# An attention and expert kernel: who issues the rows of negated maxima, and when Q is rotated and the biases are made

### What does this kernel compute?

```python
def layer(x, ctx):                      # x: 8 x 256 x 128, ctx: 8 x 64 x 128
    x = x + xattn(layernorm(x), ctx, ctx)           # time-delay aggregation: rfft, top-k of 11 delays
    y = layernorm(x)
    h = y + mla_attention(rmsnorm(y, norm1_w))      # 16 heads of 8, latent of 64, rotary Q and K, causal
    return x + h + moe(rmsnorm(h, norm2_w))         # 4 experts, the best one for each token

def mla_attention(x, Wq, Wdkv, Wuk, Wuv, Wo, ln_g, ln_b):
    q = heads(x @ Wq.T)
    latent = layernorm(x @ Wdkv.T, ln_g, ln_b)
    k, v = heads(latent @ Wuk.T), heads(latent @ Wuv.T)
    scores = causal(rope(q) @ rope(k).T / sqrt(8))
    return merge(softmax(scores) @ v) @ Wo.T
```

### What does the change do?

The two DMAs of each half of the negated maxima are issued by SyncE, between its stacks, instead of by ScalarE; only the very first half stays on ScalarE. VectorE rotates Q of sequence i + 2 in unit 3 ahead of the choice steps, the reciprocal and the normalisation of that unit, not behind them. The biases of sequence i + 3 are made in unit 5 instead of unit 1, and ScalarE's scaled and normed features of it move from unit 2 to units 6 and 7.

```diff
--- before.py
+++ after.py
@@ -388,9 +388,14 @@
             stack(sp, 0, 1, 0, 2)
             stack(sp, 1, 0)
             stack(sp, 1, 1)
-            for b in range(2, B):
-                stack(sp, b, 0)
-                stack(sp, b, 1)
+            for b in range(B):
+                m_row(sp, b, 1)
+                if has(b + 2):
+                    stack(sp, b + 2, 0)
+                if has(b + 1):
+                    m_row(sp, b + 1, 0)
+                if has(b + 2):
+                    stack(sp, b + 2, 1)
 
             pad(sp)
             sp.wait_ge(slots_ok, 3)
@@ -519,7 +524,6 @@
                         features_back(act, i + 2)
                     if u == 1 and has(i):
                         negate(act, i, 1)
-                        m_row(act, i, 1)
                     if u == 1 and has(i - 1) and has(i):
 
                         b = i - 1
@@ -537,9 +541,6 @@
                         latent_back(act, i + 2)
                     if u == 2 and has(i) and has(i + 1):
                         values_back(act, i + 1, 1 - par)
-                    if u == 2 and has(i + 3):
-                        scaled(act, i + 3)
-                        normed(act, i + 3)
                     if u == 3 and has(i) and has(i + 2):
                         high_half(act, i + 2, 0, q_sum, q_hi)
                     if falls(i, u, -1, 3):
@@ -550,7 +551,12 @@
                         high_half(act, i + 2, 1, k_sum, k_hi)
                     if u == 6 and has(i + 1):
                         negate(act, i + 1, 0)
-                        m_row(act, i + 1, 0)
+                        if not has(i):
+                            m_row(act, 0, 0)
+                    if u == 6 and has(i + 3):
+                        scaled(act, i + 3)
+                    if u == 7 and has(i + 3):
+                        normed(act, i + 3)
                     if u == (7 if has(i) else 1) and has(i - 1):
                         b = i - 1
                         act.wait_ge(x2_ok, b + 1)
@@ -1341,12 +1347,13 @@
                             normalize(dve, i - 1, c)
                     if u == 0 and has(i + 3):
                         token_stats(dve, i + 3)
-                    if u == 1 and has(i + 3):
+                    if u == 5 and has(i + 3):
                         token_biases(dve, i + 3)
                     if u == 2 and has(i) and has(i + 2):
                         latent_stats(dve, i + 2)
                     if u == 3 and has(i) and has(i + 2):
                         latent_normed(dve, i + 2)
+                        rotate(dve, i + 2, MISC, q_pe, q_tmp, q_sum)
                     if has(i - 1) and has(i) and 1 <= u <= 4:
 
                         if has(i - 2):
@@ -1355,8 +1362,6 @@
                         if has(i - 2) and 2 * u - 1 < CHOICES:
                             choose(dve, i - 2, 2 * u - 1)
                         normalize(dve, i - 1, u - 1)
-                    if u == 3 and has(i) and has(i + 2):
-                        rotate(dve, i + 2, MISC, q_pe, q_tmp, q_sum)
                     if u == 5 and has(i) and has(i + 2):
                         rotate(dve, i + 2, MISC, k_pe, k_tmp, k_sum)
                     if u == 5 and has(i - 1) and has(i):
```

### What does the profiler show before the change?

The page is one execution under the profiler, slowest core; times in us unless marked ns, Lnnn a source line. Parts: engine busy times, 40 slices in busy tenths (PEclk is TensorE's granted clock), DMA queues, the critical chain, the costliest instruction groups (busy, mean ns, idle before and its releaser), DMA issues. The chain is left out here.

```text
span 333.9 us, 6204 instructions
## 1 busy us (share of the span) xinstructions
PE 276.3 (83%) x1899; PEld 196.4 (59%) x1914; DVE 208.1 (62%) x547; ACT 121.9 (37%) x290; POOL 165.7 (50%) x341
## 2 busy tenths in 40 slices
PE   1648966967998998898799789989998984899893
PEld 1413464623766666676576566757666852499882
DVE  3867534574464974973974886695774675266551
ACT  1022105233435546446335435335435421243330
POOL 8588513123335327328327625625528365157665
PEclk9989976585899999999889979999999996999999
DMA  8910050211011011011012011001000015233320
GB/s 265 383 45 1 2 112 0 59 40 29 2 32 35 0 40 27 2 40 57 3 32 66 0 29 36 34 22 45 33 2 32 3 50 218 79 106 93 92 65 18
DMA packets 19167, 18.59 MB, mean 56 GB/s; under 512 B 2736, under 2 KB 16560, under 8 KB 19008
## 3 DMA queue, kind: packets, MB, share of 16 engines
q1 hardware_dynamic: 15504, 10.16, 10.9%
q10 hardware_dynamic: 2256, 4.90, 4.1%
q0 software_dynamic: 1376, 3.16, 2.8%
HBM read 8.77 MB, written 5.34 MB: 42 GB/s over the span
## 5 line engine op out<-in xcount | busy, mean ns | idle before, releaser
L626 POOL TENSOR_SCALAR_AFFINE_SELECT arena<-arena 128x256 f32<-128x256 f32 x128 | 52.5, 435 | 101.3 <-ACT arena L509 101.2
L788 PE MATMUL PS<-arena,vst 128*128 128x256 f32 x256 | 83.0, 407 | 2.5 <-POOL arena L626 2.5
L509 ACT ACTIVATE arena<-PS 128x768 f32<-128x768 f32 x64 | 51.8, 809 | 59.2 <-PE PS L774 59.0
L1168 DVE TENSOR_REDUCE mx<-PS 128x4 f32<-128x1024 f32 (+1 forms) x48 | 58.6, 1222 | 23.5 <-PE PS L809 22.6
L790 PEld LDWEIGHTS PS<-arena,vst 128*128 128x128 f32 x256 | 50.4, 197 | 7.4
L790 PE MATMUL PS<-arena,vst 128*128 128x128 f32 x256 | 50.6, 280 | 0.0
L788 PEld LDWEIGHTS PS<-arena,vst 128*128 128x128 f32 x256 | 40.5, 197 | 10.0 <-issue 5.0
L1154 DVE RECIPROCAL iv<-avs 64x128 f32<-64x128 f32 x32 | 30.1, 944 | 16.0 <-ACT avs L528 14.3
L1081 PE MATMUL PS<-second,vst 128*128 x152 | 31.7, 296 | 0.0
L744 POOL DMA_INDIRECT out<-vst,where x19 | 18.8, 991 | 14.4 <-DVE vst L1435 10.0
L774 PE MATMUL PS<-qs,ks 33*128 33x256 f16 (+1 forms) x256 | 22.2, 253 | 0.9 <-DMA qs<-mneg 0.9
(11 more groups left out here) (195 smaller groups left out, 465.2 us busy)
## 6 DMA issues: line engine op xcount, KB each, us to landing
vst<-sorted_rows SPq DMA_DIRECT2D x19, 128.5 KB, 2.0
qs<-parts SPq DMA_DIRECT2D x64, 32.0 KB
ks<-parts SPq DMA_DIRECT2D x60, 32.0 KB
sorted_rows<-blank SPq DMA_DIRECT2D x4, 385.5 KB, 3.8
w<-pack ACTq DMA_DIRECT2D x1, 1040.5 KB, 9.5
X<-x SPq DMA_DIRECT2D x4, 256.0 KB, 8.5
second<-pack ACTq DMA_DIRECT2D x4, 256.0 KB, 10.5
w<-pack ACTq DMA_DIRECT2D x1, 674.0 KB, 7.3
```

What stands on the lines that cost most here:

```text
L509: act.activation(probs[:, u % RING, :].rearrange("p (j c) -> p j c", j=2), EX[u % 2], ACT.Exp, scale=SCALE).then_inc(exp_ok, 1)
L626: pool.affine_select(out=blocks, in_=blocks, compare_op=ALU.is_ge, fill=0.0, base=0, pattern=[[0, 2], [1, P]], channel_multiplier=-1).then ...
L788: pe.matmul(out, vst[:, par, 0, h, :], probs[:, u % RING, (T + P) * j:(T + P) * j + T], start=(h % 8 == 0), stop=False, skip_group_check=True)
L1168: dve.tensor_reduce(mx[:, par, of_tile, 2 * slot:2 * slot + 2 * heads].rearrange("p (m j) -> p m j", j=2), max_banks(b, v).rearrange("p j ...
```

### How long did it take before?

| | |
|---|---|
| time, median of 3 runs | 338.72 us (338.64 to 338.9) |
| time of the profiled execution | 335.98 us |
| its span | 333.9 us |
| PE busy | 276.3 us (83%) |
| DVE busy | 208.1 us (62%) |
| POOL busy | 165.7 us (50%) |
| ACT busy | 121.9 us (37%) |
| mean granted TensorE clock | 0.926 |

### Faster or slower?

The edit saved 1.2% of the run time.

The changed kernel took 333.65 us (median, 333.07 to 334.21) against 338.68 us (337.92 to 338.9): a ratio of 0.9878 with a 95% interval of 0.9846 to 0.991, or 4.1 us of 338.7 by the ratio and 5.0 by the medians. The forecast was 8.8 us less.

What follows compares the result with a forecast made beforehand. The prediction took TensorE to set the pace in the attention steps and summed 6.1 + 2.2 + 1.5 - 1.0 = 8.8 us, all in line on TensorE. From 338.7 that gave 329.9 us, between 326.5 and 334.0.

Steps and rivals of the forecast that it cites:

- That TensorE sets the pace: In the attention steps TensorE was taken as the engine that sets the pace, with ScalarE and GpSimd mostly waiting for it.
- TensorE's wait for the rotation of Q: Unit 4: latents' turning needs the bank VectorE's Q rotation still reads; 6.1 us in five waits, nearly all counted as gain.
- What is given back: New waits of TensorE for row maxima, set against the gain: 1.0 us.
- The clock: Behind long waits TensorE's products ran slow, 1.06 us a pair instead of 0.60; 1.1 us lost in two steps, 2.2 us.
- The issue off ScalarE: Taking DMA issue off ScalarE frees its copies; bounded by the 3.4 us wait for the latent copy, taken as 1.5 us.
- The late biases: Leaving unit 1, where VectorE waited 12.5 us for GpSimd's power, they let reciprocals and maxima of units 1 to 3 start earlier.
- The danger named: SyncE delivering rows of maxima or the K stack late would end slower; chance of slower 0.04.
- twice the hold: A late-delivery hold of 1.8 us in each of five steps, gain cancelled, gives 338.9 us; twice that was given as 347.

### Why was the prediction right in direction and wrong in size?

The measured gain, 4.1 us by the ratio of 0.9878, comes from ScalarE's earlier copy of the weighted sums in seven steps, together with the biases that no longer stand ahead of VectorE's first reciprocal in two of them: with these parts, and the rotation of Q left where it was, the kernel took 335.22 us (ratio 0.9909). The rotation of Q, on which most of the forecast of 8.8 us rested, gave nothing that the runs can tell from zero. Moved ahead alone it left the kernel at 338.47 us against 338.41 (ratio 1.0002, 0.9959 to 1.0045). On top of the other parts it took the ratio from 0.9909 to 0.9878, with overlapping intervals, and the stretch of the 64 exponentials from 184.19 to 184.15 us.

- **That TensorE sets the pace: this step failed.** The prediction took TensorE's wait for the rotation of Q, 6.1 us in five steps, as time that an earlier rotation would give back nearly whole. The wait did go, to 0.3 us. But in units 2 to 5 it is VectorE that is full: before, in the 13.53 us from the exponential of unit 3 to that of unit 6 in step 3 it was busy for 11.64 us, and up to the end of its rotation of K it had one wait, of 0.57 us; TensorE was busy for 11.27 us at a lowered clock. The reciprocal and the normalisation that had stood ahead of the rotation now stand ahead of the row maxima of unit 3, and TensorE's wait for maxima rose from 0.8 to 6.4 us. With these maxima put first as well, the wait moved on to the output products behind the rotation of K (7.7 us), and the kernel took 336.3 us. Less work helped: with 0.75 us off the reciprocal of unit 3 in seven steps, 120 of its 128 columns left out, the changed kernel went from 333.65 to 327.38 us.
- **What is given back: seen, and mis-sized.** The prediction named the wait for maxima as what might come, said that the earlier start of the reciprocals would keep it small, and took 1.0 us for it. It was 5.6 us (6.4 less 0.8). This one term is 4.6 us too small, and the forecast gain was 3.8 us too large by the medians.
- **The clock: half right.** The prediction took 2.2 us for two slow stretches behind the long waits. One went, in step 3 (granted clock 0.87 from unit 3 to unit 6 before, 1.00 after); the one of step 4 stayed, with a wait of 1.70 us for maxima where one of 1.83 us for the rotation had been. That the waits' length alone does not decide is seen with the rotation put back in the changed kernel: there a wait of 1.94 us in step 3 was followed by no slow stretch, and one of 1.77 us in step 4 by one. What does decide stays open. A slow stretch costs some 1.3 to 1.4 us, not the 1.1 us estimated: in step 5 unit 5 took 5.41 us with ScalarE issuing the rows in the changed kernel, where there was one, and 4.05 in the changed kernel, where there was none.
- **The issue off ScalarE: right, and larger than said.** The prediction took 1.5 us from TensorE's wait for the latent copy, which fell from 3.4 to 1.4 us. The exponential of unit 2 came 0.33 to 0.40 us sooner after that of unit 1 in steps 1 to 5, because the copy of the weighted sums no longer stood behind two DMA issues of 1.19 us together. In steps 6 and 7 it came 0.76 us sooner, of which each kept 0.4 us at its end: 2.7 us in all. Alone SyncE's issue gained only 1.0 us by the ratio (0.9969): in steps 3 and 4 the first reciprocal still waited for the biases, 6.4 us into step 3 instead of 4.6.
- **The late biases: right in kind.** They free the first reciprocals of steps 3 and 4, but they gained only together with SyncE's issue. In step 3 the first reciprocal then began 1.8 us earlier, and not all of that arrived: VectorE then stood 0.65 us in each of the two steps for GpSimd's power for the latents, and the maxima of unit 3 began 0.57 us earlier in step 3. SyncE's issue with late biases and features, the rotation left where it was, gave 0.9909 (335.22 us), three quarters of the gain by the ratios and all of it in the stretch of the exponentials. With ScalarE issuing, late biases, late features and the early rotation made the kernel slower, 340.28 us, with a slow stretch of the clock in steps 3, 4 and 5.
- **The danger named, SyncE's rows coming late behind its stacks, did not show.** TensorE had no wait on the rows of maxima among its waits from 95 us on, and with ScalarE issuing them again the kernel was slower. The 347 us given for twice the hold is a slip: 18 us on 329.9 are 347.9.

The sum with what was measured: 5.8 us less wait for the rotation, 5.6 us more for maxima, 2.7 us from the copies, one slow stretch of 1.3 us, in all 4.2 us less, beside 3.7 us in the stretch of the exponentials and 4.1 us by the timed ratio. What is not split further is why the late biases and features, always moved together, gain in steps 3 and 4 only with SyncE's issue. The traces show GpSimd's power for the features later there: it began 5.05 us into step 3 before, 5.57 in the changed kernel and 6.07 with ScalarE issuing. Behind it VectorE waits for the latents' power, 0.65 us in the changed kernel and 1.00 with ScalarE issuing, but no run takes that wait away alone.

### What carries over to other kernels?

A wait of the busiest engine for another engine names the step at which the other one is late, not what an earlier place for that step is worth. First sum the work of the engine waited for, from the last event that truly held it to the next result that anyone needs: if that run has almost no idle time in it, reordering moves the wait, or adds one, and what shortens it is less work or an earlier start of the whole run. An issue of DMAs in front of a copy is worth moving when the copy starts such a run, and in that case each wait that starts the run has to go, not only one of them.

### What did the runs show of the hardware that was not expected?

- The granted clock of TensorE followed waits of well under 2 us. In the changed kernel a wait of 1.70 us in step 4 was followed by pairs of products at 1.13 us instead of 0.60, and the window had a granted clock of 0.87: a part of it ran at 1.2 GHz, the rest at 2.4. In step 3 the same wait, 1.70 us long, was followed by no slow stretch (1.00), and with the rotation put back a wait of 1.94 us there was followed by none either. With a reciprocal cut short and the waits for maxima at 0.9 us and less, no window from unit 3 to unit 6 in steps 1 to 5 was below 1.00. So 0.75 us of VectorE's work was worth 2.2 us in step 4.
- A reciprocal of 64x128 took 0.95 us and the multiplication of the same shape 0.28 us; over 8 columns the reciprocal took 0.20 us, so most of its time goes with the columns, 6.2 ns each. The Trainium skill says in the page "VectorE: DVE Perf Modes", section "First, the fixed hardware budget", that the reciprocal repeats an iterative division eight times; the traces agree with a dear reciprocal, but show no count of repeats.
- The two DMA issues of a half of the maxima took 1.19 us on ScalarE and 1.30 us on SyncE.
